# Filler matmuls at other places in a fused attention and expert kernel

## What was changed

Only the PE list changes. Unit 0 has 16 fillers instead of 24 and unit 3 has 13 instead of 24, most at other places; every other step keeps its order. The number of a filler means nothing, save that 0W0, 3W0 and 3W20 keep their waits. The other lists are only broken into lines differently.

```diff
-    0K0 0W0 0W1 0O0 0O1 0H0 0C2 0H2 1C2 0H4 0H6 1K0 0W2 0W3 0W4 0W5 0M0 0W6 0X0 0W7 0W8 0W9 0W10 0X2 0V0 0X4 0V1 0X6
-    0W11 0V2 1H0 0V3 1H2 0W12 0G0 0W13 2K0 0W14 1H4 0W15 0W16 0W17 0W18 0W19 0W20 1H6 0W21 0R1 0R3 1M0 2H0 0E0 0E1
-    1X0 0T0 0W22 0W23 0S0 0T1 1X2 1V0 0E2 1X4 0E3 0T2 0Z0 2H2 0Z1 0E4 2H4 0T3 0Z2 0E5 2H6 0Z3 0T4 1V1 0E6 2M0 1V2
+    0K0 0O0 0O1 0H0 0C2 0H2 0W0 1C2 0H4 0H6 0W8 1K0 0W1 0W10 0W2 0W5 0W6 0M0 0W4 0X0 0W34 0W35 0W42 0X2 0V0 0X4 0V1
+    0X6 0V2 1H0 0W33 0W41 0V3 1H2 0G0 2K0 1H4 1H6 0R1 0R3 1M0 2H0 0E0 0E1 1X0 0W20 0W32 0W37 0T0 0S0 0T1 1X2 1V0 0E2
+    1X4 0E3 0T2 0Z0 2H2 0Z1 0E4 2H4 0T3 0Z2 0E5 2H6 0Z3 0T4 1V1 0E6 2M0 1V2 1X6 0T5 0Z4 0Z5 2X0 1V3 0T6 0E7 2X2 0E8
...
-    1D14 3Z4 3T7 3Z5 3T8 3Z6 3Z7 3Z8 2D11 2D12 3W0 3W1 3C3 2D14 3C4 3W2 3W3 3W4 3W5 0D25 3C6 3C7 3C9 3C8 1D24 3W6
-    2D24 3W7 1D25 3W8 3D11 3D12 3D14 2D25 3W9 3W10 3W11 3W12 3W13 3W20 3W21 3W22 3W23 3W24 3W25 3W26 3W27 3W28 3W29
-    3D24 3D25
+    3E4 3E5 2C3 3Z1 3T4 2C4 3E6 3Z2 3T5 2C6 3E7 2C7 3T6 1D11 3Z3 2C10 1D12 3E8 1D14 3Z4 3T7 3Z5 3T8 3Z6 3Z7 3Z8 3W0
+    2D11 2D12 3C3 2D14 3W38 3C4 0D25 3W40 3C6 3W42 3C7 3W37 3C9 3C8 3W30 1D24 2D24 3W39 3W35 1D25 3W33 3D11 3D12
+    3D14 3W31 3W20 3W34 3W32 2D25 3D24 3D25
```

More of the change, by code:

```diff
@@ L50 @@
     "SP": """
-    0N0 0N1 1N1 2N0 0L2 1N0 0L0 0L1 0I1 0L3 2N1 0L9 0L4 3N0 0L6 0L5 0L7 0L8 2A2 2A3 0I0 3N1 2P0 0L10 0L11 1M0
-    3A2 2M0 3A3 1G0 3P0 2G0 3M0 3G0 0D25 1D25 2D25 3D25
+    0N0 0N1 1N1 2N0 0L2 1N0 0L0 0L1 0I1 0L3 2N1 0L9 0L4 3N0 0L6 0L5 0L7 0L8 2A2 2A3 0I0 3N1 2P0 0L10 0L11 1M0 3A2
+    2M0 3A3 1G0 3P0 2G0 3M0 3G0 0D25 1D25 2D25 3D25
     """,
     "POOL": """
-    0I0 0A0 0I1 0I2 1A0 0I3 2A0 0U0 0U1 0U2 0U3 0U4 0U5 0U6 0U7 0U8 3A0 0R0 0C0 1R0 2R0 0D2 1C0 0D17 3R0 2C0 1D2
-    2D2 1D17 3C0 2D17 3D2 3D17
+    0I0 0A0 0I1 0I2 1A0 0I3 2A0 0U0 0U1 0U2 0U3 0U4 0U5 0U6 0U7 0U8 3A0 0R0 0C0 1R0 2R0 0D2 1C0 0D17 3R0 2C0 1D2 2D2
+    1D17 3C0 2D17 3D2 3D17
     """,
     "ACT": """
[L59 to L66, removed]
+    0A2 0A3 0K0 0O0 1A2 0U0 0U1 1A3 0U2 1P0 0C2 1P1 0U3 1C2 2A2 1K0 1P2 0U4 0X0 0X1 2A3 0X2 0X3 0U5 0X4 0X5 0X6 0U6
+    0X7 0U7 0G0 0U8 3A2 2K0 0R2 0R3 0Q0 0E0 0Q1 0E1 1X0 1X1 0T0 0T1 1X2 1X3 0E2 1X4 1X5 0E3 0T2 0Q3 0T3 0E4 0T4 3A3
+    0E5 0E6 1X6 0T5 1X7 2X0 1G0 2X1 0T6 0E7 2X2 0E8 2X3 0T7 0T8 2X4 2X5 2X6 2X7 0C3 1R2 1R3 2G0 0C5 1E0 0Q4 1E1 0C6
+    1T0 0Q5 1E2 1T1 2C2 1T2 1E3 1T3 1E4 3K0 1E5 1T4 1E6 2R2 1T5 1E7 1T6 2R3 1T7 1E8 0D11 0D12 2E0 0D14 1T8 2E1 2T0
+    3X0 3X1 2T1 2E2 3X2 3X3 2T2 2E3 3X4 3X5 2E4 2T3 3X6 3X7 3G0 1C3 2T4 2E5 0D16 2E6 0D28 1C5 2T5 1C6 3C2 2T6 2E7
+    2E8 3R2 2T7 3R3 2T8 3E0 3E1 3T0 3T1 3E2 3E3 3T2 3T3 0D24 3E4 3E5 2C3 3T4 3E6 2C5 3T5 2C6 1D11 3E7 3T6 3E8 1D12
+    1D14 3T7 1D16 3T8 1D28 2D11 2D12 3C3 2D14 2D16 2D28 3C5 3C6 1D24 2D24 3D11 3D12 3D14 3D16 3D28 3D24
     """,
@@ L82 @@
     "PE": """
-    0K0 0W0 0W1 0O0 0O1 0H0 0C2 0H2 1C2 0H4 0H6 1K0 0W2 0W3 0W4 0W5 0M0 0W6 0X0 0W7 0W8 0W9 0W10 0X2 0V0 0X4 0V1 0X6
-    0W11 0V2 1H0 0V3 1H2 0W12 0G0 0W13 2K0 0W14 1H4 0W15 0W16 0W17 0W18 0W19 0W20 1H6 0W21 0R1 0R3 1M0 2H0 0E0 0E1
-    1X0 0T0 0W22 0W23 0S0 0T1 1X2 1V0 0E2 1X4 0E3 0T2 0Z0 2H2 0Z1 0E4 2H4 0T3 0Z2 0E5 2H6 0Z3 0T4 1V1 0E6 2M0 1V2
[L86 to L90, removed]
-    1D14 3Z4 3T7 3Z5 3T8 3Z6 3Z7 3Z8 2D11 2D12 3W0 3W1 3C3 2D14 3C4 3W2 3W3 3W4 3W5 0D25 3C6 3C7 3C9 3C8 1D24 3W6
-    2D24 3W7 1D25 3W8 3D11 3D12 3D14 2D25 3W9 3W10 3W11 3W12 3W13 3W20 3W21 3W22 3W23 3W24 3W25 3W26 3W27 3W28 3W29
-    3D24 3D25
+    0K0 0O0 0O1 0H0 0C2 0H2 0W0 1C2 0H4 0H6 0W8 1K0 0W1 0W10 0W2 0W5 0W6 0M0 0W4 0X0 0W34 0W35 0W42 0X2 0V0 0X4 0V1
+    0X6 0V2 1H0 0W33 0W41 0V3 1H2 0G0 2K0 1H4 1H6 0R1 0R3 1M0 2H0 0E0 0E1 1X0 0W20 0W32 0W37 0T0 0S0 0T1 1X2 1V0 0E2
+    1X4 0E3 0T2 0Z0 2H2 0Z1 0E4 2H4 0T3 0Z2 0E5 2H6 0Z3 0T4 1V1 0E6 2M0 1V2 1X6 0T5 0Z4 0Z5 2X0 1V3 0T6 0E7 2X2 0E8
+    0T7 2V0 0Z6 2X4 0T8 0Z7 0Z8 2V1 2X6 2V2 0C3 1R1 0C4 1R3 2V3 3H0 1E0 1E1 0C6 2C2 1T0 0C7 1E2 1T1 1Z0 1E3 1T2 1Z1
+    3H2 1E4 1T3 3K0 1E5 0C10 1Z2 3H4 1T4 1Z3 1E6 2R1 1T5 1Z4 3H6 1E7 1T6 1Z5 1E8 2R3 3M0 1T7 1Z6 0D11 2E0 0D12 0D14
+    1T8 1Z7 2E1 3X0 2T0 1Z8 2E2 2T1 3X2 3V0 2E3 2T2 2Z0 3X4 2E4 2T3 2Z1 3V1 3X6 2E5 1C3 3V2 3V3 2Z2 2T4 1C4 2E6 2Z3
+    2Z4 1C6 2T5 3C2 1C7 2Z5 2T6 2E7 2E8 3R1 2Z6 2T7 3R3 2T8 3E0 3E1 2Z7 2Z8 3T0 3T1 3E2 3E3 3Z0 3T2 1C10 0D24 3T3
+    3E4 3E5 2C3 3Z1 3T4 2C4 3E6 3Z2 3T5 2C6 3E7 2C7 3T6 1D11 3Z3 2C10 1D12 3E8 1D14 3Z4 3T7 3Z5 3T8 3Z6 3Z7 3Z8 3W0
+    2D11 2D12 3C3 2D14 3W38 3C4 0D25 3W40 3C6 3W42 3C7 3W37 3C9 3C8 3W30 1D24 2D24 3W39 3W35 1D25 3W33 3D11 3D12
+    3D14 3W31 3W20 3W34 3W32 2D25 3D24 3D25
     """,
```

## What the kernel has to compute

```python
x = x + _L0_xattn_ref(_layernorm(x), ctx, ctx, gamma)      # 8 heads over the 64 rows, softmax over 256 x 256
x = x + _L0_ffn_ref(_layernorm(x), gate_w, bias, ...)      # 16 experts, 4 chosen for each token, and a shared one
x = x + _L1_xattn_ref(_layernorm(x), ctx, ctx, W_q, ...)   # 8 heads over the 256 columns, 64 x 64 scores
x = x + _L1_ffn_ref(_layernorm(x), w1, w2, w3)             # quantised inputs, ternary weights, silu(a) * b
```

## Baseline

| what | value |
|---|---|
| time, median of 3 | 224.69 us (224.58 to 224.95) |
| profiled execution: time, and span of its slowest core (4) | 224.76 us, 222.9 us |
| spans of cores 0 to 7 | 222.0, 218.3, 218.3, 218.9, 222.9, 220.6, 218.7, 220.3 us |
| mean granted clock of cores 0 to 7 | 0.931, 0.930, 0.930, 0.945, 0.916, 0.915, 0.953, 0.946 |
| busy on core 4: PE, DVE, ACT | 194.0, 163.8, 112.8 us |
| chain that ended last: PE, DVE, DMA | 58%, 22%, 6% |

### Its profile

The page is one execution under the profiler, slowest core; times in us unless marked ns, Lnnn a source line. Parts: engine busy times, 40 slices in busy tenths (PEclk is TensorE's granted clock), DMA queues, the critical chain, the costliest instruction groups (busy, mean ns, idle before and its releaser), DMA issues.

```text
span 222.9 us, 3938 instructions; the slowest of 8 cores (218.3 to 222.9 us)
## 1 busy us (share of the span) xinstructions
PE 194.0 (87%) x1384; PEld 139.0 (62%) x1384; DVE 163.8 (73%) x447; ACT 112.8 (51%) x234; POOL 38.5 (17%) x43
## 2 busy tenths in 40 slices
PE   1757589996689999979998999999999999977884
PEld 0645474564556756646766777666867777855563
DVE  4796850199984997386899998623788779999872
ACT  3545558740778327674653335763552424435531
POOL 7427743590000000010000100000000010110100
PEclk9965855579679999999999999999999999999999
DMA  5999999656520002160200000000100000000001
GB/s 114 256 315 301 239 268 207 185 112 206 188 71 3 0 3 76 47 143 3 47 3 1 0 6 3 1 3 19 29 0 3 0 1 1 3 0 24 0 26 47
DMA packets 10139, 16.46 MB, mean 74 GB/s; under 512 B 2024, under 2 KB 7560, under 8 KB 9864
## 3 DMA queue, kind: packets, MB, share of 16 engines
q1 hardware_dynamic: 8856, 14.64, 23.5%
q10 hardware_dynamic: 1264, 1.57, 3.2%
HBM read 12.44 MB, written 2.88 MB: 69 GB/s over the span
## 4 chain that ended last, share of the span: by engine, by line
PE 58%; DVE 22%; DMA 6%; SPq 5%; issue 4%; ACT 3%; POOL 1%; ACTq 0%; DVEq 0%
PE GU L1300 19%; PE Y L1320 8%; PE OD L1251 7%; DVE mneg L870 5%; SPq L526 4%; DVE taken L902 3%; PE S L1227 3%; DMA proj<-in_w_proj 3%; PE GU L1308 2%; PE S L1195 2%; PE GU L1332 2%; DMA taken<-od_sb 2%; PE OD L1145 2%; PE Y L1145 2%; DVE late L1082 1%
## 5 line engine op out<-in xcount | busy, mean ns | idle before, releaser
L1300 PE MATMUL GU<-wgu_h,yT_split 128*128 128x512 f32 (+1 forms) x144 | 53.2, 419 | 0.3
L1320 PE MATMUL Y<-wd,work 128*128 128x256 f32 x136 | 35.1, 384 | 0.1
L870 DVE TENSOR_REDUCE mneg<-S 128x4 f32<-128x1024 f32 x27 | 32.2, 1219 | 3.4 <-PE S L1195 2.9
L649 ACT ACTIVATE E<-S 128x1024 f32<-128x1024 f32 x30 | 29.7, 1026 | 7.8 <-PE S L1227 5.2
L1300 PEld LDWEIGHTS GU<-wgu_h,yT_split 128*128 128x128 f32 x144 | 27.6, 195 | 9.7 <-issue 2.2
L1300 PE MATMUL GU<-wgu_l,yT_split 128*128 128x512 f32 (+1 forms) x72 | 28.3, 393 | 0.0
L1320 PEld LDWEIGHTS Y<-wd,work 128*128 128x128 f32 x136 | 23.9, 190 | 4.1 <-issue 0.8
L686 ACT ACTIVATE work<-GU 128x256 f32<-128x256 f32 (+1 forms) x36 | 13.4, 373 | 24.4 <-PE GU L1300 24.4
L947 DVE SCALAR_TENSOR_TENSOR work<-work,GU 128x256 f32<-128x256 f32 (+1 forms) x36 | 14.5, 402 | 12.7 <-ACT work L686 12.4
L695 ACT COPY work<-GU 128x256 f32<-128x256 f32 (+1 forms) x36 | 12.9, 362 | 21.2 <-PE GU L1308 20.8
L571 POOL TENSOR_TENSOR wgu_l<-late,wgu_h 128x1024 fp32r<-128x1024 f32 (+1 forms) x9 | 20.0, 2243 | 11.0 <-ACT wgu_h L607 10.9
(11 more groups left out here) (208 smaller groups left out, 328.0 us busy)
## 6 DMA issues: line engine op xcount, KB each, us to landing
late<-in_w_gu SPq DMA_DIRECT2D x8, 512.0 KB, 7.0
wd<-in_w_d SPq DMA_DIRECT2D x1, 2176.0 KB, 13.1
aug<-rows SPq DMA_DIRECT2D x8, 192.0 KB
late<-in_w SPq DMA_DIRECT2D x1, 1408.0 KB, 8.0
rows<-xs SPq DMA_DIRECT2D x4, 256.0 KB, 4.4
aug<-rows ACTq DMA_DIRECT2D x4, 192.0 KB
taken<-od_sb SPq DMA_DIRECT2D x24, 32.0 KB, 1.9
late<-in_w SPq DMA_DIRECT2D x1, 640.0 KB, 7.1
```

Source lines behind the costliest of these rows:

```text
L649: act.activation(E[m % 2][:, g0:g0 + 2, :, :].rearrange("p a b c -> p a (b c)"), score_buffer(u, "X", k)[:, :, :], ACT.Exp, scale=float(DH ...
L870: dve.tensor_reduce(dst, score_buffer(u, "H", k)[:, :, :].rearrange("p v (c l) -> p v c l", c=2), AX.X, ALU.max, negate=True).then_inc(s1_ ...
L1300: ins = pe.matmul(GU[m % 2][:, 0:width], b[:, c, :], a[:, at:at + width], start=(i == 0), stop=(i == len(parts) - 1))
L1320: ins = pe.matmul(Y[:, 0:L], hT[m % 3][:, i * P:(i + 1) * P], wd[:, e, :], start=(e == 0), stop=(e == NX - 1))
```

## Timing with the edit

Change in run time: -0.46%.

The changed kernel takes 223.74 us (median of 20 runs) beside 224.56 us for the kernel before in the same comparison. The ratio is 0.9954, with a 95% interval of 0.9934 to 0.9975: about 1.0 us less.

What follows compares the result with a forecast made beforehand. Bound in the tail by a chain of VectorE, ScalarE and short matmuls, at the front by TensorE where its clock is at half; 224.69 - 1.25 - 0.48 gave about 223.0 us, range 220.3 to 226.0.

Steps and rivals of the forecast that it cites:

- The tail: End of the kernel, before the last transposes: eleven fillers fewer free TensorE 2.65 us earlier; 1.25 us off.
- The front: Unit 0's attention, between 0M0 and 0G0: six fillers instead of seven, one at half clock; 0.48 us off.
- The strongest way to a slower time: Early part, eight fillers fewer: clock falls sooner or stays half longer, about 3 us, giving 226.0; slower: 0.25.

## Review

### Why the prediction was right in direction and range, and what it missed

The prediction gave 223.0 us, 1.7 us less than before; measured were 223.74 us beside 224.56, a ratio of 0.9954 (0.9934 to 0.9975), about 1.0 us less.

**The main cause.** Two groups of fillers stood on TensorE in front of work whose data was ready. Fifteen fillers ahead of the last transposes held them up, and so did two ahead of the very first operand products. With the unit 3 half of the change alone the mean span of the cores fell by 0.95 us (standard error 0.18), and with only the first two fillers moved by 0.72 us (0.18). Both together, in a second comparison of the changed kernel, gave 1.54 us (0.21).

**The tail, right.** The prediction said that the fillers ahead of the last transposes keep TensorE busy past the moment when their rows are ready, and that this is worth 1.25 us. In the traces the stretch from those rows to the last VectorE step falls from 2.94 to 1.78 us with the new unit 3 list, on 31 of 32 traced cores (1.88 on the last): 1.16 us. The 0.1 us that is missing lies in the transposes: the prediction had them end 0.33 us behind their rows, and on the slowest core they end 0.51 behind (217.79 to 218.30), while the last step follows them 1.27 us later in place of 1.35. It was a safe step since nothing in that stretch depends on the front. The Trainium skill, "TensorE: Matmul & The Clock Gate", section "Step-by-step: what each phase is for", states that matmuls stay in program order and that only weight loads are pulled ahead. The trace agrees: no transpose passed a filler, though the last rows had been there for 0.97 us when the first transpose started.

**The front, near in size by luck and wrong in cause.** The prediction took 0.48 us off for one filler fewer between the maxima and the quotient rows of unit 0's attention, run at half clock, and put no price on the two fillers at the very start. Those two account for the gain: moved alone they gave 0.72 us, and the whole front half, which also takes eight fillers out and moves others, gave 0.71. All that the front half does beyond those two is worth nothing that can be told from zero (0.02 us, error 0.25), and that includes the filler that the prediction priced. That its 0.48 came near the 0.71 is luck. The rows that should have been looked at show, on core 0, the operands ready at 6.16 us and their products starting at 7.23, after two fillers that themselves had to wait for their ones until 6.36. Without the two the delay is 0.05 us, and the first head scores start 0.52 us earlier on the mean of the cores. What the earlier start gave and what the clock gave, whose mean rose from 0.933 to 0.951 with those two moved, the runs don't separate.

**The clock at the front, no cost to be seen.** The strongest way to a slower time was that with fewer fillers the clock stays at half for longer. With the front half alone the mean clock over cores and timed runs was 0.941 (error 0.002), beside 0.933 (0.001) before, and the mean span fell. It is lower than the 0.951 with only the first two fillers moved, so the eight fillers that are gone may have cost some clock, but the two kernels' spans are level. Single cores still stay at half clock for long, a different set in each execution: in one trace of the changed kernel core 6 does from 28 to 46 us and core 5 from 32 to 46.

**What the prediction left out, the clock behind the experts.** It read the unit 3 fillers only for the time that they take. In the changed kernel the clock falls to 0.50 behind the last expert on half of the cores (eight of sixteen traced), and unit 3's second attention then takes 11.4 to 11.5 us in place of 10.04. With two fillers moved back to right ahead of the first products of that attention (3C3) no core of eight showed it. The same core of the two kernels, level at 194.37 us and with its last change of clock at 58.7 and 58.8 us, was 1.48 us apart at the next stage. This gives part of the gain back. How much of the mean span it is could not be measured (0.26 us, error 0.28), nor was it settled why the same unit 3 list with the front of before showed it on no core; eight cores may be too few to show it.

**Why 1.7 us became 1.0.** The tail and front terms as measured, 0.95 and 0.72 us of mean span, come to 1.7, and the whole change gave 1.54 of it, which is within the errors. The time takes the slowest of eight cores, whose spans in a single execution lie 4 to 5 us apart (216.7 to 221.4 in one trace of the changed kernel); it fell by 1.0 us in the first comparison and by a ratio of 0.9948 (0.9926 to 0.9969), 1.2 us, in the second. The two halves alone gave less in time than in mean span: about 0.3 us (0.9985) and 0.4 us (0.9984), neither clear of no change. The rest of the difference can't be split from the runs at hand.

### What to carry to other kernels

A filler in front of work can cost what it takes past the moment when that work's data is ready, and a filler that waits for data of its own costs that wait too. Read that from two rows, the end of the producer and the start of the consumer, at every filler, the very first ones included. Leaving fillers out altogether is no remedy: with none in the last wait the clock halved before the last product was done and 0.5 us of the 1.16 was lost, where with four fillers the clock stayed full until the work was done. When the time is that of the slowest of several cores with clocks of their own, judge a change of a microsecond by stretches between fixed events and by the mean over cores and runs.

### What the hardware showed that had not been expected

TensorE can be busy without a gap and stay at half clock. This is core 4 of the kernel before, one window of 14 us, with small products of 24 and 8 rows and of 32 columns for most of it; one group of them stands below it:

```profile
32.00:46.00 14.00, 14.00 (x135) 7.41 (x134) 2.78 (x3) 10.44 (x14) 6.35 (x4) 0.50 0.82 203
...
36.78 0.41 PE L1235 MATMUL GU<-yT_split 8*128 8x256 f32 x2
37.12 1.93 PE L1251 MATMUL OD<-E,vpad 128*32 128x256 f32 x16
```

The clock also fell to half where TensorE had not rested long. With the last fifteen fillers left out the longest wait before it fell was 1.8 us on core 0, and on core 7 of the changed kernel, behind the experts, it was 1.27 us (193.57 to 194.84).

When it changes is not fixed by the program: in two executions of the changed kernel core 4 reached the quotient rows at 42.87 and 40.87 us. In the first it had full clock from 30 to 36 us and half from 36 to 42, in the second full clock from 28 to 42. Before, with half clock from 28 to 46 us, it reached them at 46.64. The Trainium skill, "TensorE: Matmul & The Clock Gate", section "What's actually happening", says that the window in which the chip watches TensorE's activity runs freely and isn't reset when a kernel starts, and that the point of transition varies for that reason. These traces agree as far as they go: one program gave different sequences of clocks on its eight cores and on one core from run to run.
